# LSTM by sweeps: h sent in units of 2^-10, wider comparisons behind the last sweep, x added on VectorE

### Which function is being tuned?

```python
xW = jnp.einsum('ntd,dg->ntg', x, Wx) + b
c0 = jnp.zeros_like(h0)

def step(carry, xw_t):
    prev_h, prev_c = carry
    a = xw_t + prev_h @ Wh
    i = jax.nn.sigmoid(a[:, :Hd])
    f = jax.nn.sigmoid(a[:, Hd:2 * Hd])
    o = jax.nn.sigmoid(a[:, 2 * Hd:3 * Hd])
    g = jnp.tanh(a[:, 3 * Hd:])
    next_c = f * prev_c + i * g
    next_h = o * jnp.tanh(next_c)
    return ((next_h, next_c), next_h)
...
x = x + _L0_cond_ref(x, cond_1024, L0_cond_Wx, L0_cond_Wh, L0_cond_b)
return x
```

### What was edited?

The 16-bit sweeps hold h in units of 2^-10 and not 2^-11. The 16-bit h of sweep 4, in low_H, stands in the sum of what was sent for the terms of sweeps 0 to 4, so that each c has 8 terms. The second use of the low part of Wh starts one sweep later. Behind the last h, error and worst are 512 wide (one operation for each c) and not 256. x is added to h on VectorE (yT), ahead of the transposing matmuls, and not by matmuls with the identity. TensorE makes 16 products for the sums of squares and not 40; those of Wh come from one ScalarE activation early in the kernel. The order of the work behind the last sweep is changed.

```diff
...
 BY_TANH = 10
 
 
-H_SHIFT = 11
-H_UP = 2.0 ** H_SHIFT
-
-FINE = 4.0
-
-
-SHIFT = 11
+SHIFT = 10
 UP = 2.0 ** SHIFT
 DOWN = 2.0 ** -SHIFT
+
+
+H_UP = UP
+
+FINE = 8.0
 FP16_MOST = 60000.0
 
 WH_SQUARES = 200.0
...
 LOW_FROM = 4
 LOW_FIRST = [5, 6]
 
-LOW_TO = 8
-LOW_SECOND = [9, 10]
+LOW_TO = 9
+LOW_SECOND = [10, 11]
 
 
 def lstm_residual(nc, x, h0, Wx, Wh, b_in_dram, out):
...
 
         pe.wait_ge(idents_16_made, 2)
         pe.wait_ge(main.gate_done[0][c], 2 * SWEEPS)
-        for m in range(SWEEPS - 1):
+        nc.tensor.matmul(SUM_BANK[c], up_16[:, :], low_H[:, c, 2:LEN], start=True, stop=False, skip_group_check=True)
+        for m in range(LOW_FROM + 1, SWEEPS - 1):
             mm = nc.tensor.matmul(SUM_BANK[c], (up_16 if m == SWEEPS - 2 else one_16)[:, :],
-                                  sent(m, c, slice(2, LEN)), start=m == 0, stop=m == SWEEPS - 2,
+                                  sent(m, c, slice(2, LEN)), start=False, stop=m == SWEEPS - 2,
                                   skip_group_check=True)
         mm.then_inc(sent_summed, 1)
 
     def pe_squares(pe):
 
         pe.wait_ge(main.gate_done[1][0], 2 * SWEEPS)
-        wh_parts = [wh_round[:, k, n * P:(n + 1) * P] for k in range(C) for n in range(GATES * C)]
-        rows = [slice(2 + r * P, 2 + (r + 1) * P) for r in range(ROWS)]
-        late = [sent(m, c, t) for m in (SWEEPS - 4, SWEEPS - 3) for c in range(C) for t in rows]
-        last = [sent(SWEEPS - 2, c, t) for c in range(C) for t in rows]
-        for n, parts in enumerate((wh_parts, late, last)):
-            for each in parts:
-                mm = nc.tensor.matmul(SQUARES_BANK[:, n * P:(n + 1) * P], each, each,
-                                      start=n == 0 and each is parts[0], stop=each is parts[-1], skip_group_check=True)
+        for n, m in enumerate((SWEEPS - 3, SWEEPS - 2)):
+            for c in range(C):
+                for r in range(ROWS):
+                    each = sent(m, c, slice(2 + r * P, 2 + (r + 1) * P))
+                    mm = nc.tensor.matmul(SQUARES_BANK[:, n * P:(n + 1) * P], each, each, start=(n, c, r) == (0, 0, 0),
+                                          stop=(c, r) == (C - 1, ROWS - 1), skip_group_check=True)
         mm.then_inc(squared, 1)
 
-    def pe_y(pe, s, sweeps, b):
+    def pe_y(pe, s, sweeps, b, c):
         pe.wait_ge(s.gate_done[0][b], 2 * sweeps)
+        pe.wait_ge(s.yT_made[b][c], 1)
         for r in range(ROWS_B):
-            nc.tensor.matmul(Y_BANK[b][:, r * HID:(r + 1) * HID], ident[:, :], x_rows[:, b * ROWS_B + r, :],
-                             start=r == 0, stop=False, skip_group_check=True)
-        for c in range(C):
-            pe.wait_ge(s.H_made[b][c], sweeps)
-            for r in range(ROWS_B):
-                at = 2 + (b * ROWS_B + r) * P
-                mm = nc.tensor.matmul(Y_BANK[b][:, r * HID + c * P:r * HID + (c + 1) * P],
-                                      H_of(SWEEPS - 1, c, slice(at, at + P)), half_ident[:, :], start=False, stop=True,
-                                      skip_group_check=True)
+            at = (b * ROWS_B + r) * P
+            mm = nc.tensor.matmul(Y_BANK[b][:, r * HID + c * P:r * HID + (c + 1) * P], yT[c][:, at:at + P],
+                                  half_ident[:, :], start=True, stop=True, skip_group_check=True)
         mm.then_inc(s.y_summed, 1)
 
     def pe_flag(pe, s):
...
         nc.scalar.activation((tanh_16 if cheap else tanh_cell)[c][:, span(b)], cell[c][:, span(b)], ACT.Tanh,
                              scale=0.5 if by_tanh else 1.0).then_inc(s.tanh_done[b][c], 1)
 
+    def act_wh_squares(act):
+
+        act.wait_ge(wh_in, 16 * C)
+        nc.scalar.activation(wh_square_of[:, :], wh[:, :, :].rearrange("p k n -> p (k n)"), ACT.Square,
+                             accum_out=wh_squares[:, :]).then_inc(wh_squared, 1)
+
     def act_y(act, s, b):
-        act.wait_ge(s.y_summed, b + 1)
+        act.wait_ge(s.y_summed, C * (b + 1))
         for r in range(ROWS_B):
             nc.scalar.activation(y_rows[:, b * ROWS_B + r, :], Y_BANK[b][:, r * HID:(r + 1) * HID],
                                  ACT.Copy).then_inc(s.y_made, 1)
...
                                        in1=low_H[:, c, t], op0=ALU.mult,
                                        op1=ALU.subtract).then_inc(low_change_made[b][c], 1)
 
-    def dve_error(dve, b, c):
-        dve.wait_ge(main.H_made[b][c], SWEEPS)
+    def dve_yT(dve, s, sweeps, b, c):
+
+        dve.wait_ge(s.H_made[b][c], sweeps)
+        dve.wait_ge(xT_copied, b + 1)
+        nc.vector.scalar_tensor_tensor(out=yT[c][:, span(b)], in0=xT[b][:, c, :], scalar=2.0 / UP,
+                                       in1=H_of(SWEEPS - 1, c, own(b)), op0=ALU.mult,
+                                       op1=ALU.add).then_inc(s.yT_made[b][c], 1)
+
+    def dve_error(dve, c):
+        for b in range(BLOCKS):
+            dve.wait_ge(main.H_made[b][c], SWEEPS)
         dve.wait_ge(sent_summed, c + 1)
-        nc.vector.scalar_tensor_tensor(out=error[c][:, span(b)], in0=H_of(SWEEPS - 1, c, own(b)), scalar=0.5 * H_UP,
-                                       in1=SUM_BANK[c][:, span(b)], op0=ALU.mult,
-                                       op1=ALU.subtract).then_inc(main.delta_made[b][c], 1)
+        nc.vector.scalar_tensor_tensor(out=error[c][:, :], in0=H_of(SWEEPS - 1, c, slice(2, LEN)), scalar=0.5 * H_UP,
+                                       in1=SUM_BANK[c], op0=ALU.mult, op1=ALU.subtract).then_inc(error_made, 1)
+
+    def dve_worst_both(dve, c):
+        dve.wait_ge(error_made, c + 1)
+        nc.vector.tensor_reduce(worst_unit[:, c:c + 1], error[c][:, :], axis=AX.X, op=ALU.max,
+                                apply_absolute_value=True).then_inc(main.worst_found, 1)
 
     def dve_squares(dve):
         dve.wait_ge(squared, 1)
-        nc.vector.tensor_reduce(squares[:, :], SQUARES_BANK[:, 0:3 * P].rearrange("p (n c) -> p n c", n=3), axis=AX.X,
+        nc.vector.tensor_reduce(squares[:, :], SQUARES_BANK[:, 0:2 * P].rearrange("p (n c) -> p n c", n=2), axis=AX.X,
                                 op=ALU.max).then_inc(squares_found, 1)
-        dve.wait_ge(weights_made, 3)
+
+    def dve_squares_weighed(dve):
+        dve.wait_ge(weights_made, 2)
         dve.wait_ge(squares_found, 1)
-        nc.vector.tensor_tensor(out=worst_unit[:, len(UNITS):len(UNITS) + 3], in0=squares[:, :],
+        nc.vector.tensor_tensor(out=worst_unit[:, EXTRA:EXTRA + 2], in0=squares[:, :],
                                 in1=squares_weights[:, :], op=ALU.mult).then_inc(main.worst_found, 1)
 
+    def dve_wh_squares(dve):
+        dve.wait_ge(wh_squared, 1)
+        nc.vector.tensor_scalar(out=worst_unit[:, EXTRA + 2:EXTRA + 3], in0=wh_squares[:, :],
+                                scalar1=LIMIT * H_UP / WH_SQUARES, scalar2=None,
+                                op0=ALU.mult).then_inc(main.worst_found, 1)
+
     def dve_h0_square(dve):
 
         dve.wait_ge(h0_in, 16)
-        nc.vector.scalar_tensor_tensor(out=worst_unit[:, len(UNITS) + 3:len(UNITS) + 3 + C], in0=h0T[:, :],
+        nc.vector.scalar_tensor_tensor(out=worst_unit[:, EXTRA + 3:EXTRA + 3 + C], in0=h0T[:, :],
                                        scalar=LIMIT * H_UP * (H_UP / FP16_MOST) ** 2, in1=h0T[:, :], op0=ALU.mult,
                                        op1=ALU.mult).then_inc(main.worst_found, 1)
 
...
 
     def dve_flag(dve, s, found, columns, limit):
         dve.wait_ge(s.worst_found, found)
-        nc.vector.tensor_reduce(worst_row[:, :], worst_unit[:, 0:columns], axis=AX.X, op=ALU.max).then_inc(s.row_found, 1)
+        nc.vector.tensor_reduce(worst_row[:, :], worst_unit[:, columns], axis=AX.X, op=ALU.max).then_inc(s.row_found, 1)
         dve.wait_ge(s.worst_turned, 1)
         nc.vector.tensor_reduce(worst_all[:, :], WORST_ROW, axis=AX.X, op=ALU.max).then_inc(s.worst_shared, 1)
         dve.wait_ge(s.worst_shared, 1)
...
                     act_forget(act, main, *following)
                 if following == turns[1]:
                     act_start_z(act, *UNITS[-1], [O, F, I, G])
-                if now == (SWEEPS - 1, 1, 0):
-                    act_y(act, main, 0)
-            act_y(act, main, 1)
+                if following == turns[2]:
+                    act_wh_squares(act)
+            for b in range(BLOCKS):
+                act_y(act, main, b)
 
             act.wait_ge(main.flag_made, 1)
             with act.While(lambda: flag(act)):
...
                 dve_scan(dve, main, m, b, c, m < CHEAP, m >= BY_TANH)
                 if last and last[0] < SWEEPS - 1:
                     dve_delta(dve, *last)
-                if last and last[0] == SWEEPS - 1:
-                    dve_error(dve, *last[1:])
                 if following:
                     dve_product(dve, main, *following, following[0] < CHEAP, following[0] >= BY_TANH)
                 if now == turns[0]:
...
                 if last and last[0] == LOW_TO:
                     dve_low_change(dve, *last[1:])
```

(46 more changed lines are left out.)

### Where does the old version spend its time?

One profiled execution on the slowest core, in us unless ns is written; L12 is line 12 of the kernel. 1 busy time (PEld: TensorE's weight loads), 2 busy tenths in 40 slices (PEclk: granted clock), 3 DMA queues, 4 the chain that ended last, 5 costly groups with the idle time before them and its releaser, 6 DMA issues.

```text
span 119.5 us, 1825 instructions; the slowest of 8 cores (118.5 to 119.5 us)
## 1 busy us (share of the span) xinstructions
PE 92.1 (77%) x618; PEld 66.5 (56%) x618; DVE 93.3 (78%) x237; ACT 83.9 (70%) x186; POOL 6.0 (5%) x26
## 2 busy tenths in 40 slices
PE   5769999993986666776888975657998866799970
PEld 1357868872654343445666744334777644546960
DVE  0620336469899999999999999999999999918752
ACT  4270248556888888888889888866889999962040
POOL 6200370000000000000000000000000000000000
PEclk9999999999599999999999999995899999999998
DMA  2889200000000000000000000000000000000022
GB/s 77 190 205 331 78 0 0 5 0 0 0 5 0 0 0 0 5 0 0 0 0 0 0 5 0 0 0 3 0 0 5 0 0 0 3 0 0 5 88 88
DMA packets 3803, 3.27 MB, mean 27 GB/s; under 512 B 457, under 2 KB 3537, under 8 KB 3794
## 3 DMA queue, kind: packets, MB, share of 16 engines
q1 hardware_dynamic: 3778, 3.15, 8.9%
q10 hardware_dynamic: 16, 0.00, 0.0%
HBM read 2.63 MB, written 0.52 MB: 26 GB/s over the span
## 4 chain that ended last, share of the span: by engine, by line
DVE 38%; PE 31%; ACT 20%; issue 4%; DMA 4%; SPq 1%; DVEq 0%
DVE cell L400 15%; PE Z L740 14%; PE Z L256 8%; ACT gates L351 7%; DVE product L388 6%; ACT gates L345 5%; PE Z L291 4%; DMA wx<-Wx 4%; ACT gates L348 4%; DVE H L414 4%; DVE H_int L410 3%; DVE delta L439 2%; ACT tanh_cell L361 2%; PE Z L305 2%; ACT forget L356 2%
## 5 line engine op out<-in xcount | busy, mean ns | idle before, releaser
L256 PE MATMUL Z<-delta,wh_round 128*128 128x256 f16 x352 | 48.9, 286 | 18.2 <-DVE delta L426 7.3
L256 PEld LDWEIGHTS Z<-delta,wh_round 128*128 128x128 f16 x352 | 33.0, 101 | 32.8 <-DVE delta L426 11.8
L351 ACT ACTIVATE gates<-Z 128x768 f16<-128x768 f32 (+1 forms) x40 | 32.5, 812 | 4.0 <-PE Z L740 3.9
L345 ACT ACTIVATE gates<-Z 128x256 f32<-128x256 f32 (+1 forms) x52 | 19.9, 383 | 6.4 <-PE Z L256 5.5
L740 PE MATMUL Z<-xT,wx 128*128 128x256 f32 x64 | 17.4, 436 | 2.0 <-DMA wx<-Wx 2.0
L388 DVE TENSOR_TENSOR product<-gates 128x256 f16<-128x256 f16 (+1 forms) x40 | 13.6, 341 | 6.4 <-ACT gates L351 5.8
L740 PEld LDWEIGHTS Z<-xT,wx 128*128 128x128 f32 x64 | 14.0, 222 | 5.1 <-issue 2.7
L361 ACT ACTIVATE tanh_cell<-cell 128x256 f32<-128x256 f32 x28 | 11.7, 419 | 5.0 <-DVE cell L400 4.5
L400 DVE TENSOR_TENSOR_SCAN cell<-gates,cell,product 128x256 f32<-128x256 f16 (+1 forms) x20 | 14.9, 744 | 0.0
L400 DVE TENSOR_TENSOR_SCAN cell<-gates,product 128x256 f32<-128x256 f16 (+1 forms) x20 | 13.7, 682 | 0.0
L361 ACT ACTIVATE tanh<-cell 128x256 f16<-128x256 f32 x24 | 10.0, 415 | 2.7 <-DVE cell L400 2.0
(11 more groups left out here) (76 smaller groups left out, 90.2 us busy)
## 6 DMA issues: line engine op xcount, KB each, us to landing
wx<-Wx SPq DMA_DIRECT2D x4, 256.0 KB, 5.3
wh<-Wh SPq DMA_DIRECT2D x2, 512.0 KB, 7.7
x_rows<-x SPq DMA_DIRECT2D x2, 256.0 KB, 5.2
out<-y_rows SPq DMA_DIRECT2D x1, 256.0 KB, 2.2
out<-y_rows SPq DMA_DIRECT2D x2, 128.0 KB, 1.8
b_rows<-b ACTq DMA_DIRECT2D x1, 4.0 KB
h0T<-h SPq DMA_DIRECT2D x1, 1.0 KB, 8.0
b_flat<-b SPq DMA_DIRECT2D x1, 4.0 KB
```

What stands on the lines that cost most here:

```text
L256: mm = nc.tensor.matmul(z_of(b, target, g), gate_w(w, k, g, target), moved, start=False, stop=True, skip_group_check=True)
L345: nc.scalar.activation(gate_of(tiles, b, c, G), z_of(b, c, G), ACT.Tanh, scale=DOWN).then_inc(s.gate_done[b][c], 1)
L351: nc.scalar.activation(gate_of(tiles, b, c, I, 3), z_of(b, c, I, 3), ACT.Sigmoid, scale=DOWN).then_inc(s.gate_done[b][c], 1)
```

### How fast was the old version?

| what | value |
|---|---|
| time, median of 3 runs (lowest to highest) | 122.14 us (121.79 to 122.74) |
| time of the profiled execution | 121.25 us |
| its span on the slowest core (all cores) | 119.5 us (118.5 to 119.5) |
| TensorE matmul busy | 92.1 us (77%) |
| VectorE busy | 93.3 us (78%) |
| ScalarE busy | 83.9 us (70%) |
| VectorE product, H (128x256 f32, 12 each), mean of one | 420 ns, 417 ns |
| granted TensorE clock, slowest core and median of the cores of either half of the chip | 0.968; 0.995 |

### What was expected?

Behind the last sweep TensorE's queue was taken as the bound, VectorE afterwards. A flag gain of 3.3 to 3.6 us, 0 to 0.3 us from the low part and at most 0.3 us cost gave 118.7 us, range 117.8 to 120.0.

### Faster or slower?

The edit saved 0.71% of the run time.

The changed kernel takes 121.43 us (median of 11 runs) beside 122.14 us for the kernel before (median of 11 runs); the ratio is 0.9929, with a 95% interval of 0.990 to 0.9957. The ratio leaves out four executions of the changed kernel (121.67 to 124.38 us), in which the cores of one half of the chip ran longer at a lower clock, so it isn't the quotient of the two medians. The forecast was 118.7 us. The profiled execution took 121.55 us, with a span of 119.8 us on the slowest core (117.3 to 119.8 us); before it was 121.25 us and 119.5 us.

What follows compares the result with a forecast made beforehand.

Steps and rivals of the forecast that it cites:

- the time behind the last sweep: After the last sweep: VectorE sets the end, the flag ends near 114.2 to 114.5 us, not 117.84, gaining 3.3 to 3.6 us.
- comparisons and searches of 512: On VectorE behind the last H: two comparisons and two searches, each about 0.4 us plus another 0.27 us, 2.7 us.
- the later start of the low part of Wh: Four VectorE operations move from sweep 9 to sweep 10, where ScalarE has the longer turn: gain 0 to 0.3 us.
- ScalarE's square of Wh: New 2048-wide ScalarE operation, estimated at 1.9 us, falling into waits for TensorE; costs at most 0.3 us.
- the slowest way: ScalarE's table reloaded twice, TensorE's clock lost in low-part sweeps; early and middle stages lose more than the tail gains: 123.0 us.

### Why was the prediction wrong: the end was left out of the sum?

The main cause of the measured 0.7%: the flag (which says whether the recovery loop must run) came 4.1 us earlier on cores that started alike, and TensorE's branch over the recovery loop, behind the flag, took 3.6 to 4.1 us where it had taken 0.35 to 0.44 us, so that about 3.5 us of the gain were given back. With the loop cut short and every executed instruction the same, the branch took 0.35 us and the kernel 118.39 us, 0.9687 of the kernel before.

- That the time behind the last sweep would fall by 3.3 to 3.6 us, as VectorE no longer waits for TensorE's sums in the middle of the last turns and sets the end itself: right in kind, a little small. On two cores that started alike the flag came at 112.88 us and not 116.97 us, 4.1 us earlier. The comparisons and searches of 512 took 0.68 us each, as estimated, but only about 0.6 us each in the chain, as the next one starts before the one ahead has ended.
- That the later start of the low part of Wh gains 0 to 0.3 us: it gained nothing. On those two cores the last window of Wh starts at 102.57 us before and 102.59 us after.
- That ScalarE's square of Wh, at 1.9 us, falls into waits: right. It took 1.90 us and 0.19 us for reading its sum, and on those two cores the next gates started at 24.79 us before and 24.81 us after, both behind TensorE's products.
- That the slowest way would be a table reload and a lower clock: neither made the difference. Both kernels load the table once. The granted clock did fall in the sweeps on more cores: to the lower level, half of the full clock, for 3.4 us at 88 to 89 us on four cores, where before it did so at 81 to 82 us on two. But the slowest core of either kernel has two such stretches, and from the products with Wx for the second block to the last window of Wh both take 85.5 us, where cores without one take 85.0 us. Behind the last sweep the clock fell too, where TensorE is idle; with the loop cut short it had fallen on one core at 113.2 us, ahead of the branch at 114.3 us, and the branch took 0.35 us all the same.
- The step that failed was an unsaid one: that what lies behind the flag, 1.6 us to the end of the span, stays as it was, so that 3.3 to 3.6 us at the flag are as much at the end. It grew to 4.8 to 5.3 us on the eight cores. With instructions taken away, TensorE came to its branch ahead of its next 16 KB fetch and not behind it, and the target beyond the loop (some 350 instructions) had to be fetched while all engines waited: the 16 long branches of the changed kernel and of the one with 2 instructions more all end 2.5 to 3.1 us behind the start of that fetch. With 24 products for the sums of squares put back, 48 instructions more, the fetch came at 109 to 111 us, and the kernel took 117.94 us, 0.9628 of the kernel before; with 2 instructions more it took 121.17 us and the branch stayed at 3.4 to 4.1 us. With 48 instructions added in the sweeps, the profile shows the fetch late on two of eight cores, and the kernel took 120.39 us. Why it was late there stays open, and so does the exact place at which a fetch is due.

The forecast of 118.7 us would have been good for the computation alone: it lies 0.3 and 0.8 us above the 118.39 and 117.94 us of the two kernels whose branch is short on all cores. It doesn't hold for the change as it was made.

The Trainium skill has the rule, on its page "Runtime: NRT & Kernel Launch", section "Instruction fetch mechanics": instructions are fetched in order, in blocks of 16 KiB or 256 instructions, and "a taken branch whose target isn't in the current 2-page window forces a DMA fetch of the target page before execution can continue". The traces agree: fetches of 16 KB, 242 to 289 recorded instructions apart, and a branch of 3.4 to 4.1 us where the fetch comes behind its start. The distance fits too, as an estimate from the counts and the program: counted from the place of the last fetch ahead of the branch, the target lay some 600 instructions on in the changed kernel, where the branch waited, and some 440 before and 370 with the loop cut short, where it didn't; two blocks of 256 are 512.

### What carries over to other kernels?

A kernel that ends in a branch over much code can have a cost that hangs on where the branch stands in its engine's instruction stream, and a change that only removes instructions can bring it in, as here. After such a change, look at how long each engine's last branch takes and when its instruction queue fetched last, and compare the time from the last computed value to the end of the span. Where the branch waits, look first for a way to shorten the code it jumps over: with the short loop the branch was short on all eight cores, though the test left recovery out that a kernel for use needs. Instructions added ahead of the branch were less sure: 48 of them behind the last sweep worked on all eight cores, 48 in the sweeps on six. And when an optimization that shows on the path gives nothing, look behind the path's end before giving it up.

### What did the runs show of the hardware?

- A taken branch of TensorE's sequencer over some 350 instructions took 0.35 to 0.44 us where a fetch had come 4 to 8 us ahead of it, and 3.4 to 4.1 us where the last one lay some 20 us back; a fetch of 16 KB then started 0.9 to 1.6 us into the branch, which ended 2.5 to 3.1 us behind that start. On two cores with 48 instructions more that fetch started at most 0.2 us from the branch's start, and the branch took 2.6 and 3.0 us. With the loop cut to about 110 instructions the branch took 0.35 us, though the last fetch again lay some 20 us back.
- Work in idle time made the kernel faster, through the fetch that it brought ahead of the branch: with 24 more matmuls behind the last sweep the ratio was 0.9628 and not 0.9929.
- With 48 instructions added in the sweeps, the fetch came at 107 to 110 us on six cores and behind the flag on two. All eight run the same stream, but the fetch came with 1195 to 1197 instructions recorded on five cores, 1234 on one, and 1253 and 1254 on two. So the place in the stream doesn't fix the fetch's time alone; what else does was not tried.
